# Next batch's convolutions moved ahead of the last tile's end, the first table beside the first convolutions, score banks regrouped in attention, last batch summed on chip

## What was changed

In `mamba` TensorE makes convolutions 0 to 3 of the next batch after the third tile is turned, 4 and 5 after its projection, 6 after the last tile is turned and 7 after the last projection; ScalarE and VectorE take the taps of convolutions 0 to 5 before the last tile's end, 6 and 7 behind it. The fourth convolution bank is `psA[0]`, the third `psY`. The table of places is made in `mamba` beside the first batch's convolutions, and the weights for the convolutions are loaded first. In attention scores are made and clipped one at a time in three banks of 512, and three banks are shared by turned probabilities, spread reciprocals and output rows. In `project` attention's first groups are loaded in halves, from its third batch on. The last batch's output rows are loaded back, added by VectorE and stored by tile.

```diff
 def multiply (table):
-        for k in range(self.picks):
-            for t in range(NT): ...
+    def multiply(self, nc, pe, ps, k, quarter):
+        for t in range(quarter * self.QUARTER, (quarter + 1) * self.QUARTER): ...
 def time_steps:
-                table.count_and_scale(nc, pool, choice)
-                table.multiply(nc, pe, psP[:])
-                table.columns_hot(nc, dve, choice, 0)
-                table.rows_hot(nc, dve, choice, 0, 0)
-                for q in range(1, 4):
-                    table.rows_hot(nc, dve, choice, 0, q)
-                table.take(nc, dve, psP, places)
 def mamba:
-        psC = [... for ps in psS] + [ps[:] for ps in psA]
+        psC = [... for ps in psS] + [psY[:], psA[0][:]]
+        table = Places(s, "table", 1, L0_TILES, 1)
+        psP = psG[:, 0:L0_TILES]
 SyncE: w_in, xT, taps, conv_b are loaded first, on conv_in
 TensorE:
+                for q in range(2):
+                    table.multiply(nc, pe, psP, 0, q)
+                pe.wait_ge(conv_in, 3 * 16)
...
-                    if ahead:
-                        conv(i + 1, 0)
-                        conv(i + 1, 1)
-                    tail(CPB - 1)
+                    turn_tile(CPB - 2)
+                    if ahead:
+                        for n in range(4):
+                            conv(i + 1, n)
+                    output(CPB - 2)
+                    if ahead:
+                        conv(i + 1, 4)
+                        conv(i + 1, 5)
+                    turn_tile(CPB - 1, ahead)
+                    if ahead:
+                        conv(i + 1, 6)
+                    output(CPB - 1)
+                    if ahead:
+                        conv(i + 1, 7)
+                for n in range(CT):
+                    conv(0, n, n != 3)
+                    if n in (3, 5):
+                        table.multiply(nc, pe, psP, 0, (n + 1) // 2)
 VectorE:
+                table.columns_hot(nc, dve, choice, 0)
+                for q in range(4):
+                    table.rows_hot(nc, dve, choice, 0, q)
...
+                    if ahead:
+                        steps_of(i + 1)
+                        other_taps(c, i + 1, 0)
                     outputs(CPB - 2)
+                    if ahead:
+                        other_taps(c, i + 1, 2)
+                        other_taps(c, i + 1, 4)
                     outputs(CPB - 1)
+                    if ahead:
+                        other_taps(c, i + 1, 6)
 def attend_and_experts:
-        psS = [s.psum(f"psS{j}", [P, 2, SEQ]) for j in range(2)]
-        psT = [s.psum(f"psT{j}", [P, SEQ]) for j in range(2)]
+        psS = [s.psum(f"psS{j}", [P, SEQ]) for j in range(NS)]
+        psT = [s.psum(f"psT{j}", [P, SEQ]) for j in range(NT_BANKS)]   # both 3
-                        if p >= 2:
-                            pe.wait_ge(clipped, p - 1)
+                    if n >= NS:
+                        pe.wait_ge(clipped, n - NS + 1)
-                    at = n % NCL
-                    vec.tensor_scalar(scores[:, at:at + 2], psS[p % 2][:], -CLAMP, CLAMP, ALU.max, ALU.min)
+                    vec.tensor_scalar(scores[:, n % NCL], psS[n % NS][:], -CLAMP, CLAMP, ALU.max, ALU.min)
+                    if b == BATCH - 1:
+                        dve.wait_ge(last_in, 16)
+                        vec.tensor_tensor(sums[:, b % 2, t], sums[:, b % 2, t], sums[:, BATCH % 2, t], ALU.add)
+                sp.dma_start(sums[:, BATCH % 2], out_d[end * SEQ:BATCH * SEQ, :]...)
+                for t in range(CPB):
+                    sp.wait_ge(last_ready, t + 1)
+                    sp.dma_start(out_d[row:row + P, :], sums[:, end % 2, t])
-                    if rows_at(n, OUT + 2) and ...[1] == CPB - 1:
+                    if rows_at(n, OUT + 2) and ...[1] == CPB - 1 and ...[0] < BATCH - 1:
                         add_batch(rows_at(n, OUT + 2)[0])
```

More of the change, by code:

```diff
@@ L373, in rows_hot @@
                                 choice.row[k][:, q:q + self.QUARTER].unsqueeze(2).to_broadcast(part), ALU.is_equal).then_inc(self.in_row, 1)
-    def multiply(self, nc, pe, ps):
-        pe.wait_ge(self.in_column, self.picks * self.values)
-        for k in range(self.picks):
[L378 to L383, removed]
+    def multiply(self, nc, pe, ps, k, quarter):
+        if k == 0 and quarter == 0:
+            pe.wait_ge(self.in_column, self.picks * self.values)
+        pe.wait_ge(self.in_row, k * 4 + quarter + 1)
+        for t in range(quarter * self.QUARTER, (quarter + 1) * self.QUARTER):
+            mm = nc.tensor.matmul(ps, self.hot_row[:, k, t], self.valued[:, k, t].rearrange("p v c -> p (v c)"),
+                                  start=(k == 0 and t == 0), stop=(k == self.picks - 1 and t == NT - 1), skip_group_check=True)
+        if k == self.picks - 1 and quarter == 3:
+            mm.then_inc(self.tabled, 1)
     def take(self, nc, dve, ps, places):
@@ L567, in _, with time_steps @@
                         split(k)
-def time_steps(nc, C, logits, dt_bias_bc, a_log_bc, dt, a, a_rows_d, choice, places):
+def time_steps(nc, C, logits, dt_bias_bc, a_log_bc, dt, a, a_rows_d):
     N2 = 2 * NH
@@ L664, in _, with mamba @@
                                        op0=ALU.mult, op1=ALU.mult).then_inc(a_ready, 1)
-                table.take(nc, dve, psP, places)
-def mamba(nc, C, xT_d, x_d, w, dt, a, a_rows_d, out_d):
+def mamba(nc, C, xT_d, x_d, w, dt, a, a_rows_d, out_d, choice, places):
     Z_AT = 0
@@ L732, in mamba @@
         psO = [s.psum(f"psO{d}", [P, DI]) for d in range(2)]
-        psC = [ps[:].rearrange("p a b -> p (a b)") for ps in psS] + [ps[:] for ps in psA]
+        psC = [ps[:].rearrange("p a b -> p (a b)") for ps in psS] + [psY[:], psA[0][:]]
         gT = [ps[:, 0:2] for ps in psS]
@@ L848, in _, with conv @@
             def _(pe):
[L849 to L854, removed]
+                for q in range(2):
+                    table.multiply(nc, pe, psP, 0, q)
+                pe.wait_ge(conv_in, 3 * 16)
+                def conv(i, n, not_first=True):
                     m = ORDER[n]
@@ L873, in turn @@
                 def turn(i, ahead):
-                    for n in range(2, CT):
-                        conv(i, n)
                     for t in range(CPB):
@@ L974, in tail, with output @@
                         mm.then_inc(bank_ready, 1)
+                    def output(t):
+                        use = TAIL_AT + 2 * t
                         drained(pe, i, use + 1)
@@ L991, in turn @@
                         diagonal(u - 1)
-                        if u >= 4 and u % 2 == 0:
-                            tail(u // 2 - 2)
+                        if u in (4, 6):
+                            turn_tile(u // 2 - 2)
+                            output(u // 2 - 2)
+                    turn_tile(CPB - 2)
                     if ahead:
-                        conv(i + 1, 0)
-                        conv(i + 1, 1)
-                    tail(CPB - 1)
-                for n in range(2):
-                    conv(0, n)
+                        for n in range(4):
[14 more added lines that the diff above has]
+                        table.multiply(nc, pe, psP, 0, (n + 1) // 2)
+                pe.wait_ge(weights_in, 5 * 16)
+                pe.wait_ge(diag_ready, DI // P)
+                pe.wait_ge(wout_ready, DI // P)
+                pe.wait_ge(table.read, 1 + table.values)
                 with pe.Fori(0, BATCH - 1) as b:
@@ L1006, in _ @@
             def _(act):
[L1007 to L1030, removed]
@@ new lines, in _, with silu, first_tap @@
+                act.wait_ge(conv_in, 3 * 16)
+                act.wait_ge(padded, 1)
+                def silu(i, n):
+                    act.wait_ge(conv_done, i * CT + n + 1)
+                    if n == 0:
+                        act.wait_ge(diag_used, i * U)
+                        act.wait_ge(off_ready, i * 6)
+                        act.wait_ge(near_ready, i)
+                    nc.scalar.activation(xc[:, ORDER[n], 1:1 + SEQ], acc[:, n % 4], ACT.Silu).then_inc(xc_ready, 1)
+                def first_tap(i, n):
+                    m = ORDER[n]
+                    act.wait_ge(conv_made, i * CT + n + 1)
+                    if n >= 4:
+                        act.wait_ge(xc_ready, i * CT + n - 3)
+                    else:
+                        act.wait_ge(xc_ready, i * CT)
+                    nc.scalar.activation(acc[:, n % 4], psC[n % 4], ACT.Identity, bias=conv_b[:, m:m + 1],
+                                         scale=taps[:, m, TAPS - 1:TAPS]).then_inc(tap0, 1)
@@ new lines, in squares @@
+                def squares(i, t):
+                    act.wait_ge(gated, i * CPB + t + 1)
+                    if t == 0:
+                        act.wait_ge(rstd_ready, i * CPB)
+                    act.wait_ge(squared, i * CPB + t)
+                    nc.scalar.activation(sq[:], y[:, t % 2], ACT.Square, accum_out=ssum[:, t:t + 1]).then_inc(squared, 1)
+                    act.wait_ge(squared, i * CPB + t + 1)
```

(140 more changed lines are left out.)

90 lines of the change are left out of this document (41 added, 49 removed).

## The computation

```python
def reference(x, ...):                       # x: (8, 512, 256)
    xn = layernorm(x)
    x = x + bidirectional_ssd(xn, ...) + top1_experts(xn, ...)   # layer 0
    xn = layernorm(x)
    x = x + attention(xn, ...) + top2_experts(xn, ...)           # layer 1
    return x

# layer 0 mixer, one sequence of 512 tokens
z, xBC, dt = split(u @ in_proj_w.T)          # 512, 1024, 16 columns
xBC = silu(causal_conv_4_taps(xBC) + conv_b)
Y = ssd(x * dt, A * dt, B, C, chunk=128)     # forwards and backwards
y = Y_fw + Y_bw + x * (x @ fc_D_w.T + D)
out = rmsnorm(y * silu(z)) * norm_w @ out_proj_w.T

# layer 1 mixer, 16 heads of 16
scores = clip(q @ k.T / 16) * decay          # 512 x 512 for each head
out = softmax(clip(scores)) @ v @ Wo
```

## Where the time went without the edit

| quantity | value |
|---|---|
| median of three runs | 2195.45 us |
| profiled execution, its own time / its span | 2210.93 us / 2209.2 us |
| mean granted clock of TensorE | 0.927 |
| busy in the span: TensorE, VectorE, ScalarE, GpSimd | 83%, 67%, 45%, 21% |
| 400 to 700 us (`mamba`): TensorE, VectorE, ScalarE busy, clock | 262.88, 243.77, 85.71 us, 0.94 |
| 1400 to 1700 us (attention): TensorE, VectorE, ScalarE busy, clock | 274.81, 242.32, 241.13 us, 1.00 |
| first and last first-tap in `mamba` (L1026) begin | 125.0 us, 740.8 us |
| last output projection (L2017) begins, and lasts | 2194.24 us, 3.84 us |
| last accumulating DMA (L1933) is issued from | 2198.89 us |

### Its profile

The page is one execution under the profiler, slowest core; times in us unless marked ns, Lnnn a source line. Parts: engine busy times, 40 slices in busy tenths (PEclk is TensorE's granted clock), DMA queues, the critical chain, the costliest instruction groups (busy, mean ns, idle before and its releaser), DMA issues. The chain is left out here.

```text
span 2209.2 us, 32764 instructions
## 1 busy us (share of the span) xinstructions
PE 1842.2 (83%) x10026; PEld 1235.0 (56%) x10026; DVE 1480.6 (67%) x2866; ACT 1004.9 (45%) x2291; POOL 453.8 (21%) x412
## 2 busy tenths in 40 slices
PE   5378898898888869899955694899989898989896
PEld 2246566566556559799942252464646464545453
DVE  5567877878788752122227685878787878787774
ACT  2031341331331312122202253878786879787875
POOL 2023314314314232422111202010111102020101
PEclk9578999899999979899977796999999999999999
DMA  4232121112112119555435295253333334333311
GB/s 166 68 125 70 64 76 57 66 57 85 57 66 85 48 68 320 192 184 174 166 94 190 85 250 162 56 98 75 90 86 80 92 77 87 77 87 77 85 22 20
DMA packets 143207, 225.53 MB, mean 102 GB/s; under 512 B 17661, under 2 KB 109439, under 8 KB 143072
## 3 DMA queue, kind: packets, MB, share of 16 engines
q1 hardware_dynamic: 123360, 178.90, 26.8%
q0 software_dynamic: 19712, 44.97, 8.2%
HBM read 173.74 MB, written 50.99 MB: 102 GB/s over the span
## 5 line engine op out<-in xcount | busy, mean ns | idle before, releaser
L2091 ACT ACTIVATE att_prob<-att_scores,att_shift 128x512 f32<-128x512 f32 x512 | 378.6, 740 | 36.4 <-DVE att_shift L2160 36.3
L2144 DVE TENSOR_SCALAR att_scores<-att_psS 128x1024 f32<-128x1024 f32 x256 | 312.3, 1220 | 97.7 <-PE att_psS L1973 54.8
L1983 PEld LDWEIGHTS att_psT<-ident,att_prob 128*128 128x128 f32 x2048 | 228.7, 141 | 261.0 <-ACT att_prob L2091 145.3
L2100 ACT COPY att_pT<-att_psT 128x512 f32<-128x512 f32 x512 | 301.9, 590 | 157.4 <-PE att_psT L1983 154.3
L1983 PE MATMUL att_psT<-ident,att_prob 128*128 128x128 f32 x2048 | 310.9, 279 | 73.5 <-ACT att_pT L2100 58.8
L2152 DVE CUSTOM_DVE_ANT_0 att_scores<-att_scores,first_decay 128x512 f32<-128x512 f32 x512 | 334.7, 682 | 0.0
L1973 PE MATMUL att_psS<-first_ks,first_qs 128*128 128x512 bf16 x512 | 155.2, 386 | 26.9 <-DVE att_scores L2144 13.7
L1377 PE MATMUL ffn_psH<-ffn_xT,ffn_w 128*128 128x128 f32 x1248 | 151.2, 280 | 6.6 <-issue 5.9
L1377 PEld LDWEIGHTS ffn_psH<-ffn_xT,ffn_w 128*128 128x128 f32 x1248 | 149.9, 197 | 11.3 <-issue 9.4
L1168 DVE TENSOR_TENSOR_SCAN mamba_L<-mamba_am,mamba_begin 128x1024 f32<-128x1024 f32 x64 | 146.4, 2309 | 13.0 <-PE mamba_psY L956 13.0
L1441 DVE TENSOR_SCALAR ffn_hT<-ffn_psH,ffn_b 128x128 f32<-128x128 f32 x156 | 44.2, 344 | 165.2 <-PE ffn_psH L1377 138.5
(11 more groups left out here) (277 smaller groups left out, 2903.7 us busy)
## 6 DMA issues: line engine op xcount, KB each, us to landing
ffn_w<-in_w SPq DMA_DIRECT2D x39, 1024.0 KB
mamba_am<-a_rows SPq DMA_DIRECT2D x64, 512.0 KB, 3.9
first_qs<-q_parts SPq DMA_DIRECT2D x256, 64.0 KB
first_ks<-k_parts SPq DMA_DIRECT2D x256, 64.0 KB
xn<-xn_all SPq DMA_DIRECT2D x16, 512.0 KB, 5.7
ffn_w<-in_w POOLq DMA_DIRECT2D x8, 1024.0 KB, 6.1
att_w<-in_inter POOLq DMA_DIRECT2D x7, 1024.0 KB, 6.5
att_w<-in_outer POOLq DMA_DIRECT2D x7, 1024.0 KB
```

What stands on the lines that cost most here:

```text
L1983: mm = nc.tensor.transpose(ps[:, k * P:(k + 1) * P], prob[:, n % NP, k * P:(k + 1) * P], C.ident[:])
L2091: nc.scalar.activation(prob[:, n % NP], scores[:, n % NCL], ACT.Exp, bias=shift[:, h % 2, t:t + 1], accum_out=total[:, octet % 2, t, j, i: ...
L2100: nc.scalar.copy(pT[:, h % HEADS_T, :, t * P:(t + 1) * P], bank_of("turn", n)[:].rearrange("p (k q) -> p k q", k=CPB)).then_inc(pT_ready, 1)
L2144: vec.tensor_scalar(scores[:, at:at + 2], psS[p % 2][:], -CLAMP, CLAMP, ALU.max, ALU.min).then_inc(clipped, 1)
```

## Timing with the edit

The edit saved 3.1% of the run time.

The changed kernel takes 2128.3 us (median of four runs, 2126.43 to 2132.81) against 2196.38 us for the kernel before (2194.64 to 2198.13): a ratio of 0.9693, 95% interval 0.9675 to 0.9711, or 68.1 us less.

What follows compares the result with a forecast made beforehand. TensorE was taken to bound attention's steps (92% busy), with TensorE 88% and VectorE 81% busy in mamba. Savings of 38, 13, 18 and 4 us sum to 73 us, giving 2122 us, range 2085 to 2160 us.

Steps and rivals of the forecast that it cites:

- Boundaries: In mamba, next batch's taps fill idle time at seven batch boundaries: 5.5 us of TensorE's idle time each, 38 us saved.
- The table: Making the table half in TensorE's idle time before the first convolution, half between convolutions VectorE paces, saves 13 us.
- Attention: In attention a third turn bank cuts TensorE's waits for ScalarE's copies, against 37 us more clipping on VectorE: 18 us net.
- The feared way to 2215 us: VectorE's shorter clips stall TensorE in attention, mamba boundaries stay near their old length: 2215 us; chance of slower 0.03.
- The end: At the kernel's end, adding the last batch's result on chip and storing by tile should save 4 us.

## Afterwards

### Why the prediction was right, and which of its sizes was not

The prediction of 2122 us (2085 to 2160) as the sum of four savings, 73 us, met 2128.3 us, 68.1 us less than before. No single part is the main cause. Undone one at a time in the changed kernel, the parts cost 18.9 us (third turn bank in attention), 17.4 us (order at `mamba`'s batch boundaries), 13.6 us (table beside the first convolutions) and 13.8 us (attention's first groups loaded earlier, and the last batch's result added on chip), 63.7 us together. The other 4.4 us are not assigned; each of the costs is known to about 2 us.

- Boundaries, forecast at 38 us: this is the step that failed. It credited 5.5 us at each of seven boundaries, from a mean idle share of TensorE of about 11 us per batch and a wait of VectorE of 7.1 us. Putting the old order back costs 17.4 us, 2.5 us each; two traces at a granted clock of 0.94 in that stretch, one with each order, are 23 us apart, 3.3 us each (617.6 us from first to last output tile, and 594.6 us, the latter with attention's old loads and the old end). While VectorE waited, TensorE worked: its idle time in the work that was reordered was 3.4 us at a boundary, of which 1.4 us stayed. Over the whole stage its waits were 94.2 us with the old order and 77.7 us with the new one, 16.5 us less. The other 7 us or so of its idle time per batch lie elsewhere (2.0 us ahead of the diagonal products, 1.7 us ahead of the state products, 1.6 us ahead of the first two tiles' projections, and smaller ones), where the new order does nothing. VectorE starts on the taps earlier and then waits for them instead: 37.4 us for ScalarE's first taps, where it was 7.5 us before. Its wait for TensorE's small products x fc_D also rose, from 16.8 to 27.0 us, but not by the order: with the old order in the changed kernel it was 26.8 us. That TensorE's work sets the pace behind the boundary was tried: with 12 of 16 of these products left out in each batch (the output then differs) the kernel took 2111.6 us, 16.7 us less, and 6.4 us of that wait were left.
- The table, forecast at 13 us: putting it back into the time steps costs 13.6 us. The size held, the reason given only in part. Of the gain 7 us lie in the time steps themselves, where VectorE no longer makes the table's one-hot rows between the steps of softplus (decays turned at 85.7 instead of 92.9 us), which the prediction did not name. Against it, the first batch takes 6.3 us longer from VectorE's first tap to the first output tile (76.2 for 69.9 us); with the table back in the time steps it still takes 75.0 us, so little of that is the table's. What is seen there in both is a wait of TensorE of 7.5 us ahead of its first gate products, for VectorE, which now scales the other weights behind its taps.
- Attention, forecast at 18 us as a third turn bank against dearer clips: the bank brings 18.9 us by itself and attention's stretch went from 806.9 to 787.1 us. The clips did cost what was forecast in VectorE's busy time (37 us said, 36.4 us measured), but nothing in the time: with single clips in four banks and two turn banks the stretch took 807.0 us. VectorE had 136 us free even in the shorter stretch after the change (busy 651.3 of 787.1 us). The feared way to 2215 us, a price for which no sum was given and in which clips stall TensorE, did not come: TensorE waited 8.3 us for clips in the steady part. The Trainium skill, in Perfetto Trace Analysis, section Matmul Optimizations, advises to leverage all eight PSUM banks. The runs here agree only in part: one bank unused cost 18.9 us, but using all eight with the extra one for scores cost 20.9 us against the changed kernel. It is the bank's role that counts.
- The end, forecast at 4 us from 10.3 us behind the start of the last accumulation: it brought 7 us, as the last tile's store and the end of the program take 3.1 us behind VectorE's last piece, and the accumulating DMA of all four tiles 10.7 us. The term was too small.
- Not in the sum: attention's first groups, loaded in halves from the third batch of the projections on, bring 8 to 9 us from the last q product to the first clip. Behind the last q product 23 of their loads of 64 KB were issued before, 15 after, and the first clip's wait fell from 23.7 to 14.5 us. The Trainium skill, in the same page's section DMA Optimizations, says that splitting a DMA may let some of it start sooner; the trace agrees for halves and an earlier start together, and no run separated the two.

That the sum came out near is luck in part: the boundaries brought about 21 us too little, while attention's first groups and the end brought about 10 us and the unassigned rest 4 us that were not counted. Only the terms for the table and for the third turn bank held in size.

### What to carry to other kernels

When work is moved ahead on a waiting engine, price the move by the idle time of the engine that feeds it within the very stretch that is reordered (3.4 us a boundary here, where the move brought 2.5 to 3.3 us), not by the wait that one sees (7.1 us) nor by a mean idle share. A wait that is longer after a change need not come from the part one thinks of: put that part back alone and read the wait again. With PSUM banks to divide, count which engine's waits each shared group of banks ends: one bank for the pair in which each waited for the other was worth 19 us here, and the same bank for scores nothing. Finer instructions on an engine with room cost busy time but no time here, and loads and the last store are worth a look at every stage's end.

### What the runs showed of the hardware

A stage that nobody touched can differ by 18.6 us between two of the eight traces: `one_expert_each` took 280 us in seven of them and 298.5 us in one, where 40 us of it held 10.7 us of TensorE's idle time, a wait of ScalarE of 15.5 us for a DMA, and a granted clock of 0.80. A landmark table over all stages shows such a thing; a difference of two spans (84.5 us here, where the medians give 68.1) hides it. In `mamba` the granted clock also differs between executions: the stretch from the first to the last output tile took 594.6 to 605.5 us in five traces with the same code there; over that stretch the mean clock was 0.94 in the shortest, 0.93 in the changed kernel's own with 597.2 us, and 0.92 in the longest. TensorE was busy 528.5 us in the shortest and 543.9 us in the longest, with the same instructions. So a trace of one variant beside a trace of another can differ by 11 us in a stage that neither touches.
